# Local attention: rotary tables scaled ahead of time, queries left undivided, keys' inverse lengths first, squares formed by DVE

**Trace summary.** The page is one execution under the profiler, slowest core; times in us unless marked ns, Lnnn a source line. Parts: engine busy times, 40 slices in busy tenths (PEclk is TensorE's granted clock), DMA queues, the critical chain, the costliest instruction groups (busy, mean ns, idle before and its releaser), DMA issues. The chain is left out here.

```text
span 1014.6 us, 19711 instructions; the slowest of 8 cores (995.4 to 1014.6 us)
## 1 busy us (share of the span) xinstructions
PE 919.4 (91%) x7302; PEld 565.4 (56%) x7302; DVE 775.2 (76%) x1836; ACT 593.0 (58%) x1059; POOL 318.0 (31%) x357
## 2 busy tenths in 40 slices
PE   4899999999999999999987888997879889997887
PEld 2553343333334333333333766887779767876786
DVE  5787777788888888888820688998775589997864
ACT  2453655556666665656664437886743457886631
POOL 2461011000000000000000358997330169994240
PEclk9986888889999999999999899999999999998999
DMA  6430001111112111111000345644320245644001
GB/s 202 138 97 26 26 8 32 33 31 29 30 31 69 33 32 32 32 32 32 5 8 10 79 96 133 149 112 96 94 71 8 71 112 128 149 104 126 8 16 32
DMA packets 51854, 64.83 MB, mean 64 GB/s; under 512 B 13139, under 2 KB 33582, under 8 KB 51758
## 3 DMA queue, kind: packets, MB, share of 16 engines
q1 hardware_dynamic: 51758, 63.57, 24.5%
HBM read 28.66 MB, written 6.17 MB: 34 GB/s over the span
## 5 line engine op out<-in xcount | busy, mean ns | idle before, releaser
L685 ACT ACTIVATE a_pr<-a_w 128x1024 f32<-128x1024 f32 (+9 forms) x289 | 264.7, 958 | 148.5 <-PE a_w L551 145.3
L783 DVE TENSOR_REDUCE a_mx<-a_b 128x1 f32<-128x512 f32 x338 | 217.8, 684 | 37.0 <-PE a_b L523 36.7
L523 PE MATMUL a_b<-a_kp,a_qp 96*128 96x512 bf16 x551 | 184.7, 403 | 8.6 <-DVE a_mx L783 4.6
L540 PE MATMUL a_w<-a_qp,a_kp 99*128 99x512 bf16 (+36 forms) x832 | 183.0, 327 | 7.1 <-ACT a_pr L685 3.9
L570 PE MATMUL a_po<-a_pr,a_v 128*32 128x289 f32 x2048 | 161.1, 425 | 0.1
L790 DVE CUSTOM_DVE_ANT_0 a_junk<-a_b,a_gw 128x512 bf16<-128x512 f32 x184 | 126.1, 686 | 19.0 <-PE a_b L523 12.5
L540 PEld LDWEIGHTS a_w<-a_qp,a_kp 99*128 99x128 bf16 x832 | 76.6, 101 | 96.1 <-ACT a_pr L685 25.0
L523 PEld LDWEIGHTS a_b<-a_kp,a_qp 96*128 96x128 bf16 x551 | 43.9, 98 | 128.5 <-issue 69.2
L1693 POOL TENSOR_TENSOR l_p<-l_p,l_rc 128x512 f32<-128x512 f32 (+1 forms) x72 | 99.8, 1411 | 19.9 <-DVE l_rc L1586 19.9
L1319 PE MATMUL l_G<-l_weights,l_hT 128*128 128x512 f32 x342 | 90.1, 409 | 2.0 <-DVE l_hT L1515 1.9
L1457 ACT ACTIVATE l_p<-l_p,l_nm 128x256 f32<-128x256 f32 (+1 forms) x144 | 71.1, 498 | 18.8 <-DVE l_nm L1577 18.6
(11 more groups left out here) (241 smaller groups left out, 1603.7 us busy)
## 6 DMA issues: line engine op xcount, KB each, us to landing
l_keys<-l_queries SPq DMA_DIRECT2D x114, 128.0 KB, 2.4
l_queries<-l_queries SPq DMA_DIRECT2D x76, 128.0 KB, 2.4
k_parts<-raw SPq DMA_DIRECT2D x8, 384.0 KB, 2.8
a_kp<-k_parts SPq DMA_DIRECT2D x16, 192.0 KB, 3.5
raw<-in_wqkv SPq DMA_DIRECT2D x6, 512.0 KB, 5.4
raw<-in_w SPq DMA_DIRECT2D x2, 1408.0 KB, 8.5
l_tab<-in_rotary SPq DMA_DIRECT2D x19, 128.0 KB, 2.4
xk<-in_x SPq DMA_DIRECT2D x4, 512.0 KB, 6.3
```

Of the source, the lines that this page charges most:

```text
L523: eng.matmul(bk, qp[s][0:96, qb * 128:qb * 128 + 128], kp[s][0:96, c * 512:c * 512 + 512], start=True, stop=True).then_inc(full, 1)
L540: m = eng.matmul(w[:, o:o + w_], kp[s][0:99, kb * 128:kb * 128 + 128], qp[s][0:99, q:q + w_], start=bk not in begun, stop=True, skip_group ...
L685: t = eng.activation(pr[:, o:o + w], wide[n % 2][:, 0:w], ACT.Exp, scale=0.25)
L783: t = eng.tensor_reduce(mx[g % 2][:, qb, c:c + 1], banks[i], X, ALU.max)
```

**Timings so far.**

- time, median of 3 runs: 1024.31 us (1009.09 to 1025.82)
- profiled execution, its own time: 1016.46 us
- span of its slowest core: 1014.6 us (the cores: 995.4 to 1014.6)
- busy, share of the span: PE 91%, DVE 76%, ACT 58%, POOL 31%
- 575 to 690 us (local attention, first layer), busy: PE 102.90, DVE 101.22, ACT 77.90, POOL 94.27 of 115.00 us; clock 0.98
- 600 to 680 us (its steady part), busy: PE 72.34, DVE 71.07, ACT 58.95, POOL 70.88 of 80.00 us; clock 0.98
- 840 to 920 us (in the second layer), busy: PE 72.21, DVE 74.77, ACT 62.05, POOL 74.09 of 80.00 us; clock 0.96

**Computes.**

```python
q, k, v = jnp.split(h @ wqkv, 3, axis=-1)          # 8 heads of 64
q = l2norm(q) * qs                                 # q / |q|, per head and row
k = l2norm(k) * ksc
q, k = rotary_xpos(q, k)                           # q*cos*s + rotate_half(q)*sin*s ; k with 1/s
# each block of 128 rows sees its own block and the one before
sim = jnp.einsum('bhwid,bhwjd->bhwij', q * 8.0, k)
sim = jnp.where(mask, -jnp.finfo(sim.dtype).max, sim)
attn = jax.nn.softmax(sim, axis=-1)
out = jnp.einsum('bhwij,bhwjd->bhwid', attn, bv)
x = x + out @ wo                                   # then the gated feed-forward
```

**Modification.**

- The tables: 19 scaled tables (10 for the first layer, 9 for the second) are made during the first attention: loaded, multiplied by POOL, stored to device memory. The local attention loads them ready; its POOL multiplication per block is gone.
- The lengths: POOL's power is two instructions, first for the 8 keys' lengths, then for the 8 queries'. DVE multiplies only the keys by theirs; the queries stay undivided, and the factor enters in the masking operation of the scores, where the constant -1 was (keys' tables carry the minus now, and the mask a positive value).
- TensorE's transposes of the queries wait for the rotated sum alone.
- The squares of q and k move from ACT to DVE, behind the second masking of the round.

```diff
+TABLES = [(layer, w) for layer in range(2) for w in range(layer, NX)]
+def table_at(n, later):
+    i, k = divmod(n - later - 79, 9)
+    return i if k == 0 and 0 <= i < len(TABLES) else None
...
+        def scale_table(i):                                   # first attention, POOL
+            pool.wait_ge(s_rsc, 32)
+            pool.wait_ge(s_rt[i % 2], 16 * (i // 2 + 1))
+            eng.tensor_tensor(rt[i % 2][:, :], rt[i % 2][:, :], rsc[:, TABLES[i][0], :], ALU.mult).then_inc(s_rtscaled, 1)
...
+        def load_table(i):                                    # first attention, SP
+            layer, w = TABLES[i]
+            if i > 1:
+                sp.wait_ge(s_rtstored[i % 2], 16 * (i // 2))
+            eng.dma_start(rt[i % 2][:, :], a["rotary"][:, w, :, :, :].rearrange("p a b d -> p (a b d)")).then_inc(s_rt[i % 2], 16)
+        def store_table(i):
+            layer, w = TABLES[i]
+            sp.wait_ge(s_rtscaled, i + 1)
+            eng.dma_start(S0.tables[layer, w], rt[i % 2][:, :]).then_inc(s_rtstored[i % 2], 16)
...
         def qk_T(t, n):
-            pe.wait_ge(s_ready, t + 1)
+            pe.wait_ge(s_ready if n else s_rot, t + 1)
...
-        def squares(t):                                       # ACT
-            eng.activation(sq[:, :, :, :], qk[:, :, :, :], ACT.Square).then_inc(s_sq, 1)
...
+        def squares(t):                                       # DVE
+            dve.wait_ge(s_qk, 2 * t + 2)
+            if t:
+                dve.wait_ge(s_sqr, t)
+            eng.tensor_tensor(sq[:, :, :, :], qk[:, :, :, :], qk[:, :, :, :], ALU.mult).then_inc(s_sq, 1)
...
         def scale(t):
-            flat = t1[s][:, :, :, :].rearrange("p a h d -> p (a h) d")
+            keys = t1[s][:, 1, :, :]
             dve.wait_ge(s_rot, t + 1)
-            dve.wait_ge(s_inv, t + 1)
-            eng.tensor_tensor(flat, flat, ri[s][:, :].unsqueeze(2).to_broadcast([128, 16, DL]), ALU.mult).then_inc(s_ready, 1)
+            dve.wait_ge(s_kinv, t + 1)
+            eng.tensor_tensor(keys, keys, ri[t % 3][:, HL:].unsqueeze(2).to_broadcast([128, HL, DL]), ALU.mult).then_inc(s_ready, 1)
...
         def sim(t, pair):
+            dve.wait_ge(s_qinv, t + 1)
-                                             m[:, k, :].rearrange("p k n -> p (k n)"), -1.0, -LOWEST, ALU.add, ALU.min, nm[t % 2][:, hh:hh + 1])
+                                             m[:, k, :].rearrange("p k n -> p (k n)"), ri[t % 3][:, hh:hh + 1], -LOWEST, ALU.add, ALU.min, nm[t % 2][:, hh:hh + 1])
...
             on(sim, n - 2, 1)
+            if n >= EARLY:
+                on(squares, n)
             on(qk_lo, n - 1, 1)
...
-        def scale_table(t):                                   # local attention, POOL
-            eng.tensor_tensor(tab[t % 3][:, :, :, :], tab[t % 3][:, :, :, :], qsc[:, :, :, :], ALU.mult).then_inc(s_table, 1)
...
             pool.wait_ge(s_ss, t + 1)
-            eng.tensor_tensor(ri[s][:, :], ss[s][:, :], nh[:, :], ALU.pow).then_inc(s_inv, 1)
+            if t > 2:
+                pool.wait_ge(s_ready, t - 2)
+            if t - 3 >= Q0:
+                pool.wait_ge(s_mx, pos(t - 3, 3))
+            for part, full in ((slice(HL, 2 * HL), s_kinv), (slice(0, HL), s_qinv)):
+                eng.tensor_tensor(ri[t % 3][:, part], ss[s][:, part], nh[:, part], ALU.pow).then_inc(full, 1)
...
-            eng.dma_start(tab[t % 3][:, :, :, :], a["rotary"][:, F + t, :, :, :]).then_inc(s_tab[t % 3], 16)
+            eng.dma_start(tab[t % 3][:, :, :, :].rearrange("p a b d -> p (a b d)"), S0.tables[layer, F + t]).then_inc(s_tab[t % 3], 16)
```

More of the change, by code:

```diff
@@ L109, in __init__ @@
         self.s_ve0, self.s_rs0 = sem("ve0_made"), sem("rs0_made")
+        self.tables = nc.dram_tensor("scaled_tables", [2, NX, 128, 4 * DL], F32, kind="Internal").ap()
     def load_wqkv(self, eng, a, layer):
@@ L410, in attention @@
     lam, lam4 = sb("lam", [128, 1]), sb("lam4", [128, 1])
+    rt, rsc = [sb(f"rt{i}", [128, 4 * DL]) for i in range(2)], sb("rsc", [128, 2, 4 * DL])
     nh, warm = sb("nh", [128, 4]), sb("warm", [128, 4])
@@ L444, in attention @@
     s_xpart, s_px, s_rowx = ph.sem("extra_max_part"), ph.sem("extra_max_parts"), ph.sem("extra_row")
+    s_rsc, s_rt, s_rtscaled, s_rtstored = ph.sem("rsc"), ph.sems("rt", 2), ph.sem("rt_scaled"), ph.sems("rt_stored", 2)
     PACK = 16 * 6
@@ L979, in gpsimd @@
                 extra_row(extra_at(n, EXTRA_TURNED))
+            if table_at(n, 3) is not None:
+                scale_table(table_at(n, 3))
             if n > 0 and n % 6 == 0 and n // 6 <= BLOCKS + 1:
@@ L1104, in sync @@
                 pack(packs[n])
+            if n == 70:
+                for layer in range(2):
+                    eng.dma_start(rsc[:, layer, :], a["qsc"][layer].partition_broadcast(128)).then_inc(s_rsc, 16)
+            if table_at(n, 0) is not None:
+                load_table(table_at(n, 0))
+            if table_at(n, 6) is not None:
+                store_table(table_at(n, 6))
             if after:
@@ L1111, in sync @@
                 S0.load_wqkv(eng, a, 0)
+        for i in range(2):
+            sp.wait_ge(s_rtstored[i], 16 * ((len(TABLES) + 1 - i) // 2))
         sp.wait_ge(s_xs, 2)
@@ L1125 @@
 HL, DL = 8, 64
-NEG = -3.3895313892515355e38
+OUTSIDE = 3.0e26
 FC, TAIL = 5, 42
@@ L1149, in rotary @@
     e = np.float32(8.0)
-    q, k = np.stack([cos * s * e, sin * s * e], 1), np.stack([cos / s, sin / s], 1)
+    q, k = np.stack([cos * s * e, sin * s * e], 1), -np.stack([cos / s, sin / s], 1)
     return np.ascontiguousarray(np.stack([q, k], 1).astype(np.float32).reshape(NX, 128, 2, 2, DL).transpose(1, 0, 2, 3, 4))
@@ L1157, in causal @@
     r, c = np.arange(128)[:, None], np.arange(128)[None, :]
-    before, own = np.where(c >= r, 0.0, NEG), np.where(c <= r, 0.0, NEG)
-    none = np.full((128, 128), NEG)
+    before, own = np.where(c >= r, 0.0, OUTSIDE), np.where(c <= r, 0.0, OUTSIDE)
+    none = np.full((128, 128), OUTSIDE)
     m = np.concatenate([before, own], 1)
@@ L1215, in local_layer @@
     tab = [sb(f"tab{i}", [128, 2, 2, DL]) for i in range(3)]
-    qsc = sb("qsc", [128, 2, 2, DL])
     mask = [sb(f"mask{i}", [128, 2, 128]) for i in range(3)]
@@ L1224, in local_layer @@
     st, warm = sb("st", [128, 2, 6]), sb("warm", [128, 4])
-    ss, ri = [sb(f"ss{i}", [128, 16]) for i in range(2)], [sb(f"ri{i}", [128, 16]) for i in range(2)]
+    ss, ri = [sb(f"ss{i}", [128, 16]) for i in range(2)], [sb(f"ri{i}", [128, 16]) for i in range(3)]
     qT, kT = ([M.queries[:, (2 * i + k + 4) * 512:(2 * i + k + 4) * 512 + 512].rearrange("p (a n) -> p a n", a=4) for k in range(2)] for i in range(2))
@@ L1238, in local_layer @@
     wraw_c = wraw.rearrange("p (c n) -> p c n", n=D)
-    s_ident, s_qsc, s_cw = S0.s_ident, ph.sem("q_scale"), ph.sem("cw")
+    s_ident, s_cw = S0.s_ident, ph.sem("cw")
     s_sh, s_z, s_tab = ph.sems("sh", 2), ph.sem("zero_row"), ph.sems("tab", 3)
@@ L1250, in local_layer @@
     s_pc, s_oh, s_ol, s_res = (ph.sem(n) for n in ("pT_copied", "o_hi", "o_lo", "res"))
-    s_prod, s_sqr, s_ss, s_inv, s_rot, s_ready, s_table = (ph.sem(n) for n in ("products", "sq_summed", "ss", "inverse", "rotated", "ready", "table"))
+    s_prod, s_sqr, s_ss, s_kinv, s_qinv, s_rot, s_ready = (ph.sem(n) for n in ("products", "sq_summed", "ss", "key_inverse", "query_inverse", "rotated", "ready"))
     def place(t, k):
@@ L1434, in qkv @@
                 eng.activation(v[t % 5][:, :], G[0][:, :], ACT.Copy).then_inc(s_v, 1)
-        def squares(t):
-            act.wait_ge(s_qk, 2 * t + 2)
-            if t:
-                act.wait_ge(s_sqr, t)
-            eng.activation(sq[:, :, :, :], qk[:, :, :, :], ACT.Square).then_inc(s_sq, 1)
         def qk_hi(t, n):
@@ L1488, in scalar @@
             on(qk_hi, n - 1, 0)
-            on(squares, n)
             on(qkv, n, 2)
@@ L1519, in rotate @@
             dve.wait_ge(s_qk, 2 * t + 2)
-            dve.wait_ge(s_table, t + 1)
+            dve.wait_ge(s_tab[t % 3], 16 * (t // 3 + 1))
             dve.wait_ge(s_wql, 3)
@@ L1673, in gpsimd @@
         pool = Queue(eng)
-        def scale_table(t):
-            pool.wait_ge(s_tab[t % 3], 16 * (t // 3 + 1))
-            pool.wait_ge(s_qsc, 16)
-            eng.tensor_tensor(tab[t % 3][:, :, :, :], tab[t % 3][:, :, :, :], qsc[:, :, :, :], ALU.mult).then_inc(s_table, 1)
         def lengths(t):
@@ L1702, in gpsimd @@
         pool.wait_ge(s_nh, 1)
-        scale_table(0)
         for h in range(2):
@@ L1709, in gpsimd @@
                 on(normalise, n - 3, pair)
-            on(scale_table, n + 1)
             on(lengths, n)
@@ L1749, in sync @@
         load_table(0)
-        eng.dma_start(qsc[:, :, :, :].rearrange("p a b d -> p (a b d)"), a["qsc"][layer].partition_broadcast(128)).then_inc(s_qsc, 16)
         load_table(1)
```

**Effect.** The edit cost 3.7% of the run time.

The changed kernel takes 1052.38 us (median, 1048.96 to 1058.48) beside 1022.87 us for the kernel before; the ratio is 1.0372, with an interval of 1.0235 to 1.0510. The ratio compares only the runs in the faster of the chip's two states, so it is not the quotient of the two medians. The kernel is slower by 3.7%, outside the range of 1000 to 1031 us. The loss lies in the rounds of the local attention: in the traces of the two kernels, over the eight cores, the first to the tenth sum of squares of the first layer took 111.4 to 112.1 us before and 131.2 to 132.4 after, the first to the ninth of the second layer 98.8 to 100.5 and 116.6 to 117.6.

What follows compares the result with a forecast made beforehand. POOL bounds the local attention's round before, DVE after: 12.8 us, 0.15 less, or 2 us over some 15 rounds. With 2 to 3 us per layer from filling and draining, some 7 us in sum: 1017 us, range 1000 to 1031.

Steps and rivals of the forecast that it cites:

- POOL sets the round before, with DVE just behind, and loses that place.: Local attention's steady round: POOL fills all 12.94 us, DVE 12.5 of 12.9; after the change DVE sets the round.
- the forecast of about 11.8 us: POOL's work in a steady round once the table's 1.18 us is gone, the halved power costing about the same in all.
- The squares cost 1.6 us, between 1.21 alone and 1.99 beside a busy POOL.: DVE's steady round gains the squares: 1.21 us alone, 1.40 to 1.99 beside a busy POOL, taken as 1.6.
- The multiplication by inverse lengths falls from 1.99 to about 0.65 us.: DVE's steady round: half the multiplication goes, the rest runs while POOL raises the queries; 1.99 us becomes about 0.65.
- The rest of DVE's round stays.: DVE's steady round: 12.54 us changes only by +1.6 for squares and -1.35 for the multiplication, giving 12.8 us.
- the forecast without its 1.6 us of squares: DVE's forecast steady round, 12.54 + 1.6 - 1.35 = 12.8 us, with the squares' term left out.
- Filling and draining save 2 to 3 us per layer.: Pipeline ends of the local attention: earlier keys' power and queries turned without it save perhaps 2 to 3 us per layer.
- The scaled tables cost a microsecond or less in the first attention.: First attention: the 19 tables scaled there fall into POOL's idle time and cost a microsecond or less.
- The strongest way to the other side: 1.99 us of squares and longer maskings, a round of 13.5 us and 1034 us.: Local attention: squares beside POOL's sum take 1.99 us, eight maskings lengthen; DVE's round 13.5 us, kernel about 1034 us.

**Why the prediction was wrong.**

The kernel became 3.7% slower because the squares were put on DVE at a moment when POOL adds the two rotated products. DVE's product of two operands in SBUF stands still until POOL's sum, which also reads SBUF, is over: the squares take 2.83 us a round where alone they take 1.21. DVE had only 0.40 us to spare in a round of 12.94 us, and the round became 15.86 us. With the squares back on ACT and all else of the change kept, the late rounds took 13.11 us and the kernel 1011.22 us, 0.84% less than before; with the squares alone moved to DVE in the kernel before, the round was 15.92 us and the kernel took 1069.24 us in one run beside 1022.01. In the traces the stretch from the first sum of squares of the first layer to the end of the kernel took, as a mean of the eight cores, 433 us before, 465 with the change, 420 with the squares back on ACT and 477 with the squares alone moved.

- *POOL sets the round before, with DVE just behind, and loses that place.* Right. After the change POOL's work in a round is 5.11 + 2.39 + 3.25 = 10.75 us, and it idles 5.1 us. The power cost a little more in two halves, 3.25 us for 2.91. That POOL fell 1.0 us below the forecast of about 11.8 us lies in its four divisions, which took 6.45 us before and 5.11 after. One by one, before the change, they are these:

```profile
647.09 1.04 POOL L1693 TENSOR_TENSOR l_p<-l_p,l_rc 128x512 f32<-128x512 f32 x1
648.09 2.02 POOL L1693 TENSOR_TENSOR l_p<-l_p,l_rc 128x512 f32<-128x512 f32 x1
650.07 2.02 POOL L1693 TENSOR_TENSOR l_p<-l_p,l_rc 128x512 f32<-128x512 f32 x1
652.06 1.48 POOL L1693 TENSOR_TENSOR l_p<-l_p,l_rc 128x512 f32<-128x512 f32 x1
```

  Undisturbed, a division takes 1.04 us. DVE's multiplication by the inverse lengths ran from 647.23 to 649.22 and its first rotary product from 649.80 to 651.20, and the division that met each of them stood for about a microsecond. So part of the time in which POOL seemed to have no gap was a wait for DVE.
- *The squares cost 1.6 us, between 1.21 alone and 1.99 beside a busy POOL.* This is the step that failed: they took 2.83 us. I read the spread of the like products as a stretching by a busy neighbour and took a value inside it. It is a wait: 1.1 us of work plus whatever is left of POOL's instruction when DVE's begins. The 1.99 us was such a sum too: the multiplication of 647.23 met 0.9 us of a division and ended 1.09 us behind it. The timeline of the kernel before had what was needed. POOL's sum ran from 654.65 to 657.05, and DVE came to the place of the squares, behind the second pair of maskings, at 654.70:

```profile
654.70 0.08 DVE L1577 DVE_READ_ACCUMULATOR2_ANT l_nm<- 128x1 f32 x1
```

  So 2.35 us of the sum were left, and with 1.1 of work that makes 3.4 us. With the squares alone moved to DVE they took just that, 3.42 us; with the whole change the sum begins 0.65 us ahead of the squares, and they take 2.83. The multiplication by the inverse lengths even had a maximum of 4117 ns, which I quoted and did not follow. It is this pair of the kernel before, DVE's product and POOL's three divisions:

```profile
912.35 4.12 DVE L1552 TENSOR_TENSOR raw<-raw,l_ri 128x1024 f32<-128x1024 f32 x1 [0.65 <-POOL l_ri L1686]
```

```profile
912.35 3.02 POOL L1693 TENSOR_TENSOR l_p<-l_p,l_rc 128x512 f32<-128x512 f32 x3
```

  The divisions end at 915.37 and the product at 916.47, 1.10 us later. The Trainium skill, page "SBUF — State Buffer", section "Who interferes with whom", says that a DVE instruction with two SBUF inputs contends with a GpSimd instruction that reads SBUF. The Trainium skill, same page, section "SBUF: two separate sides", says that whichever of the two starts first has the shared ports for its whole instruction while the other blocks. The trace agrees with both for the sum: the slow squares end 1.08 to 1.09 us behind it, and when the squares began first, the sum took 3.27 us instead of about 2.4.
- *The multiplication by inverse lengths falls from 1.99 to about 0.65 us.* Right: 0.67 us, as it now runs beside the power of the queries and not beside a division.
- *The rest of DVE's round stays.* It did not; this step failed too. The first rotary product went from 1.40 to 2.09 us, since it now begins just behind another of POOL's divisions and waits for all of it; the eight maskings grew by 0.50 us together, which I had named as a danger and left out of the sum; and DVE idles 1.02 us a round for ACT, 0.62 more than before. These add 1.8 us that no term held; shorter small rows gave back 0.5. Putting the constant back into the maskings took 1.05 us off the late rounds, as it also brought the rotary product back to 1.25 us. Even with the squares on ACT, when they cost DVE nothing, the late rounds are 13.11 us, where the forecast without its 1.6 us of squares comes to 11.2: the rest of the change gains nothing in a late round.
- *Filling and draining save 2 to 3 us per layer.* About right for the draining, the stretch from the last sum of squares to the feed-forward's first transposes: as a mean of the eight cores it shrank from 32.2 to 29.2 us in the first layer and from 29.7 to 26.3 in the second. With the squares on ACT it shrank to 27.1 and 26.5 us, and that is where most of the 0.84% comes from, together with some 3 us in the first layer's early rounds.
- *The scaled tables cost a microsecond or less in the first attention.* Not settled. POOL makes them in 0.73 us each in its idle time, but the first sum of squares starts between 563.3 and 582.2 us on the cores of the kernel before and between 565.5 and 587.0 after, so a cost of that size can't be read.
- *The strongest way to the other side: 1.99 us of squares and longer maskings, a round of 13.5 us and 1034 us.* It named the right two parts, with the squares 0.84 us short, and neither the later rotary product nor the idle time.

Holding the sum back until the squares were done parted the wait from the work: the squares came down to 1.22 us, the round to 14.85 us and the kernel to 1041.91 us, ratio 1.0202 to the kernel before. So 1.6 us of the 2.83 was wait, but only 1.0 us of the round came back, as 0.6 us of the wait went to the next small DVE instruction. The 1.22 us of work alone is more than DVE had free.

**What to carry to other kernels.**

A DVE duration that spreads, such as 1211 / 1985 / 4117 ns for one shape, can hold a wait that no idle column shows, and so can POOL's, such as 1.04 and 2.02 us for one division. Look up which POOL instruction was running when the long ones began, and price a moved instruction at its new place as its own time plus the rest of that POOL instruction. Before work goes to an engine that idles 0.40 us in a round of 12.94, that price decides the change, and the relief of another engine does not. A small shift can change the price: 0.24 us decided whether the rotary product took 1.25 or 2.09 us.

**What the runs showed of the hardware.**

- POOL's power did not hold DVE up as its sum did. The product with the keys' inverse lengths began at 675.14 us, while the power of the queries ran until 675.61, and took 0.67 us; over the 19 blocks of core 4 it took 669 to 693 ns. The other way round there was a wait: two powers that began at 588.49 us, while DVE's own sum of the rotated products ran from 589.98 to 591.21, took 4.21 us together instead of 3.25. The rule that the first to start blocks the other for its whole instruction, which the Trainium skill has on the page "SBUF — State Buffer", section "SBUF: two separate sides", does not hold for the power ahead of DVE's product: the measurement decides, and what in the power leaves the way free was not tested.
- The wait also catches a tiny DVE instruction: the clamp of 16 values a row, one SBUF input, took 0.78 us instead of 0.17 beside POOL's sum and ended at 654.75, just behind the sum's 654.71, while a reduction over 1024 values beside the same sum took its usual 1.20 us. In the kernel before it took 0.54 us in the same way and ended at 657.08, behind the sum's 657.05.
- A factor read per row instead of a constant costs the masking operation of 256 values 61 ns (476 and 415 ns).
